# A graph network on one core: VectorE's compares and weighings with at most one tensor from SBUF, and ScalarE making the sort's values

**Profiler page.** How to read it: one execution, slowest core, us unless ns; L and a number is a source line. 1 busy time by engine, 2 the same in 40 slices (tenths; PEclk the granted TensorE clock), 3 DMA queues, 4 the chain that set the end, 5 groups by cost and what they waited for, 6 DMA issues and landing times. The chain is left out here.

```text
span 3920.0 us, 48070 instructions
## 1 busy us (share of the span) xinstructions
PE 2635.7 (67%) x16220; PEld 2424.7 (62%) x16220; DVE 2323.5 (59%) x5265; ACT 1074.9 (27%) x3071; POOL 2849.0 (73%) x2436
## 2 busy tenths in 40 slices
PE   1355655656777877777737777777777777777774
PEld 0355555645666767767726666666666666666664
DVE  8777777776655555554525555555556555555555
ACT  2000000000111111111104444444444444444444
POOL 4788777776577777777757777767777777777773
PEclk9777777877898989888957888888888888888887
DMA  6233333332477775665554332333323323333326
GB/s 159 63 62 55 58 54 48 56 52 53 55 84 88 84 91 83 82 80 81 77 94 104 71 71 66 67 67 69 67 63 72 70 64 67 67 66 71 67 57 165
DMA packets 304555, 290.84 MB, mean 74 GB/s; under 512 B 74187, under 2 KB 265736, under 8 KB 304074
## 3 DMA queue, kind: packets, MB, share of 16 engines
q0 software_dynamic: 77568, 160.16, 26.2%
q1 hardware_dynamic: 221252, 123.12, 15.4%
q10 hardware_dynamic: 5488, 4.45, 0.4%
HBM read 254.97 MB, written 34.23 MB: 74 GB/s over the span
## 5 line engine op out<-in xcount | busy, mean ns | idle before, releaser
L592 POOL DMA_INDIRECT rows<-h_table,srcT x1198 | 1435.6, 1198 | 490.5 <-issue 407.8
L597 POOL DMA_INDIRECT rows<-msg_table,srcT x1198 | 1373.9, 1147 | 485.2 <-issue 372.6
L1435 PE MATMUL ps<-selbuf,xbuf 128*128 128x256 f32 x2912 | 845.5, 437 | 430.3 <-DVE selbuf L1125 411.9
L1435 PEld LDWEIGHTS ps<-selbuf,xbuf 128*128 128x128 f32 x2912 | 596.8, 218 | 529.9 <-issue 447.7
L1401 PE MATMUL ps<-select,rows 128*128 128x128 f32 x4792 | 742.5, 308 | 269.3 <-DMA rows<-h_table,srcT 209.0
L1401 PEld LDWEIGHTS ps<-select,rows 128*128 128x128 f32 x4792 | 707.3, 222 | 311.5 <-DMA rows<-h_table,srcT 227.9
L1420 PE MATMUL ps<-table,obuf 128*128 128x128 f32 (+1 forms) x5824 | 815.1, 297 | 4.3 <-DVE obuf L1107 4.3
L1420 PEld LDWEIGHTS ps<-table,obuf 128*128 128x128 f32 x5824 | 780.8, 214 | 6.1 <-DVE obuf L1107 5.7
L687 ACT COPY xbuf<-ps 128x387 f32<-128x387 f32 (+2 forms) x434 | 225.2, 519 | 1918.5 <-PE ps L1420 1914.5
L1107 DVE TENSOR_TENSOR obuf<-slo_all,pcol 128x384 f32<-128x384 bf16 (+2 forms) x868 | 482.9, 597 | 13.3 <-PE ps L1420 13.1
L1088 DVE SCALAR_TENSOR_TENSOR select<-iota_c,dstW,select 128x128 f32<-128x128 f32 x1173 | 331.6, 345 | 234.1 <-ACT select L748 234.0
(11 more groups left out here) (206 smaller groups left out, 2024.0 us busy)
## 6 DMA issues: line engine op xcount, KB each, us to landing
slo_all<-slo_tab SPq DMA_DIRECT2D x182, 128.0 KB
slo_all<-slo_tab SPq DMA_DIRECT2D x238, 96.0 KB
rows<-h_table,srcT POOLq DMA_INDIRECT x1198
rows<-msg_table,srcT POOLq DMA_INDIRECT x1198
late<-ad_row SPq DMA_DIRECT2D x85, 128.0 KB, 3.3
msg_table<-msgb SPq DMA_DIRECT2D x98, 66.0 KB
table<-msg_table SPq DMA_DIRECT2D x14, 451.5 KB, 7.0
h_table<-table SPq DMA_DIRECT2D x7, 896.0 KB, 4.6
```

The costliest lines, as they stand in the source:

```text
L592: pool.indirect_dma_start(out=rows[:, s % 2, j, 0:D], out_offset=None, in_=h0_table, in_offset=bass.IndirectOffsetOnAxis(ap=srcT[:, s, j:j ...
L597: pool.indirect_dma_start(out=rows[:, s % 2, j, :], out_offset=None, in_=msg_table, in_offset=bass.IndirectOffsetOnAxis(ap=srcT[:, s, j:j ...
L1435: last = t.matmul(ps_acc, lhsT=x_of(layer, n)[:, i, 0:D], rhs=sel_of(layer, n)[:, i], start=(b == 0), stop=(b == NBK - 1))
```

**Starting point.**

| what | value |
|---|---|
| time, median of 3 | 3904.22 us (3895.34 to 3911.43) |
| the profiled execution's own time | 3922.53 us |
| its span | 3920.0 us |
| TensorE (PE) matmuls busy | 2635.7 us (67%) |
| VectorE (DVE) busy | 2323.5 us (59%) |
| ScalarE (ACT) busy | 1074.9 us (27%) |
| GpSimd (POOL) busy | 2849.0 us (73%) |
| `make_o` compares, L1107 (two tensors in SBUF), DVE | 482.9 us, 868 of them |
| `weigh_group`, L1088, DVE | 331.6 us, 1173 of them |
| `weigh_chunk`, L1125, DVE | 308.5 us, 728 of them |
| `make_sel` compares, L1116, DVE | 222.3 us, 182 of them |
| `select_group` compares, L1079, DVE | 196.9 us, 276 of them |

**Reference program.**

```python
edge_index = jnp.stack([src, dst])
h = jnp.maximum(_layernorm(x, axis=-1), 0.0)
# layer 0
self_conv = h @ w_s
agg = segment_sum((h @ w_n)[src], dst)
x = x + relu(self_conv + agg)
h = jnp.maximum(_layernorm(x, axis=-1), 0.0)
# layer 1
att = sigmoid(h[src] @ W_att[:d] + h[dst] @ W_att[d:] + b_att)
aggregated = segment_sum((h[src] @ W_msg + b_msg) * att, dst)
gi = aggregated @ W_ih.T + b_ih
gh = h @ W_hh.T + b_hh
r, z = sigmoid(i_r + h_r), sigmoid(i_z + h_z)
n = tanh(i_n + r * h_n)
h_new = (1.0 - z) * n + z * h
x = x + gamma * (h_new - mean) * rsqrt(var + BN_EPS) + beta   # mean, var over the nodes
```

**Change tried.** The constant rows of numbers that VectorE compares with stand in PSUM where the other operand is a tensor in SBUF (`ps_iota_r`, `ps_iota_b`, `ps_one`, `ps_ends`, and in layer 1 `ps_iota_c` and `ps_iota_d`). The other compares become one `tensor_scalar` per tile, in which the second operand is a scalar per partition: 4 or 5 instructions in place of one in `select_group` and `make_sel`. The products that make the sort's values (`edge_v`) move to ScalarE, as 74 small copies with a scale per partition for each of the 14 groups, which read `edge_s`, a copy of the scalars that VectorE makes. ScalarE also clears `agg` for each node block in place of VectorE. The check of the sort's counts, which was made in slot `SYNC`, moves to just behind the chunk of that slot (not shown: each engine's own lines for it).

```diff
@@ -231,10 +232,18 @@
         ps_c = ps[:, 5, P:2 * P]
         ps_h = ps[:, 6, 0:P]
         ps_m = ps[:, 6, P:P + W0]
+
         ps_before = ps[:, 7, 0:NBK]
-        ps_total = ps[:, 7, 64:64 + NBK]
-        ps_rows = ps[0:64 + NBK, 7, P:2 * P]
-        ps_dcol = ps[:, 7, 2 * P:2 * P + NBK]
+        ps_dcol = ps[:, 7, 0:NBK]
+        ps_total = ps[:, 7, 52:52 + NBK]
+        ps_rows = ps[0:64 + NBK, 7, 104:104 + P]
+        ps_iota_b = ps[:, 7, 232:232 + NBK]
+        ps_ends = ps[:, 7, 284:284 + NBK]
+        ps_one = ps[:, 7, 336:337]
+        ps_iota_r = ps[:, 7, 340:340 + P]
+
+        ps_iota_c = ps[:, 7, 0:P]
+        ps_iota_d = ps[:, 7, P:P + GW]
         ps_gen = ps[:, 5, 0:P]
         ps_g1 = [ps[:, 5 + c, :] for c in range(2)]
         ps_w = ps[:, 6, :]
...
@@ -671,13 +680,25 @@
             bad = act.value_load(bad_i[0:1, 0:1], min_val=0, max_val=1)
             general(0, bad)
 
-            def keep_sort(g, part):
-                if part == 0:
-                    act.wait_ge(half_mm, 2 * g + 2)
-                    if g:
-                        act.wait_ge(slo_out, 16 * g)
-                    nc.scalar.copy(rowsT[0:64 + NBK, :], ps_rows).then_inc(sort_kept, 1)
-                    nc.scalar.copy(rows_b[:], ps_rows[0:NBK, :]).then_inc(sort_kept, 1)
+            def keep_sort(g):
+                act.wait_ge(half_mm, 2 * g + 2)
+                if g:
+                    act.wait_ge(slo_out, 16 * g)
+                nc.scalar.copy(rowsT[0:64 + NBK, :], ps_rows).then_inc(sort_kept, 1)
+                nc.scalar.copy(rows_b[:], ps_rows[0:NBK, :]).then_inc(sort_kept, 1)
+
+            def sort_values(g, h, part):
+                t0, t1 = (0, HALF) if h == 0 else (HALF, TW)
+                mid = (t0 + t1) // 2
+                act.wait_ge(place_kept, g + 1)
+                if g or h:
+                    act.wait_ge(half_mm, 2 * g + h)
+                for t in range(t0, mid) if part == 0 else range(mid, t1):
+                    for q in range(2):
+                        last = nc.scalar.activation(edge_v[:, t - t0, 64 * q:64 * q + NBK], hotb[:, :, t], ACT.Copy,
+                                                    scale=edge_s[:, q, t:t + 1])
+                if part:
+                    last.then_inc(half_ready, 1)
 
             def keep_x(layer, n):
                 act.wait_ge(x_done[layer], n + 1)
...
@@ -691,7 +712,9 @@
                 nc.scalar.copy(h0T[:, m % 2], ps_t).then_inc(n0_h0T, 1)
 
             def std0(m):
+                k = NODES[0][m][1]
                 act.wait_ge(n0_var, m + 1)
+                nc.scalar.copy(agg[:, block_cols(k)], zeros[:])
                 nc.scalar.activation(nst[:, m % 2, 8:9], nst[:, m % 2, 7:8], ACT.Sqrt, bias=eps[:, 0:1]
                                      ).then_inc(n0_std, 1)
 
...
+                g, part = divmod(u, SORT_EVERY)
+                if g < NG and part == 7:
+                    keep_sort(g)
                 for n in chunks_at(0, u):
                     keep_x(0, n)
+                    if n == SYNC_CHUNK:
+                        act.wait_ge(flag_b, 5)
+                        bad_b = act.value_load(bad_i[0:1, 1:2], min_val=0, max_val=1)
+                        general(1, bad_b)
                 if (m := at(0, u, 1)) is not None:
                     std0(m)
+                if g < NG and part in (1, 2, 4, 5):
+                    sort_values(g, part // 4, (part - 1) % 3)
 
             act.wait_ge(flag_b, 5)
             bad1 = act.value_load(bad_i[0:1, 2:3], min_val=0, max_val=1)
...
@@ -814,8 +840,9 @@
             dve.wait_ge(consts, 7)
             v_.tensor_copy(iota_c[:], small_i[:, 0:P])
             v_.tensor_scalar(iota_d[:], small_i[:, 0:GW], 1.0, None, ALU.add)
-            v_.tensor_scalar(iota_r[:], small_i[:, 0:P], 1.0, None, ALU.add)
-            v_.tensor_copy(iota_b[:], small_i[:, 0:NBK])
+            v_.tensor_scalar(ps_iota_r, small_i[:, 0:P], 1.0, None, ALU.add)
+            v_.tensor_copy(ps_iota_b, small_i[:, 0:NBK])
+            v_.memset(ps_one, 1.0)
             v_.tensor_scalar(jbase[:], small_i[:, 0:TPB], float(STRIDE), None, ALU.mult)
             v_.tensor_copy(blkbase[:], small_i[:, GW:GW + NB])
             v_.tensor_scalar(rowbase[:], rr_i[:, 0:1], float(P), None, ALU.mult)
...
@@ -1076,16 +1103,16 @@
                 if s:
                     dve.wait_ge(sums_part[0][g], s)
                 of = dstP[:, s - (NP - 1), j0:j1] if s >= NP - 1 else dstW[:, s, j0:j1]
-                v_.tensor_tensor(select[:, j0:j1], of.unsqueeze(2).to_broadcast([P, j1 - j0, P]),
-                                 iota_c[:].unsqueeze(1).to_broadcast([P, j1 - j0, P]), ALU.is_equal
-                                 ).then_inc(sel_ready[0][g], 1)
+                for j in range(j0, j1):
+                    last = v_.tensor_scalar(select[:, j], iota_c[:], of[:, j - j0:j - j0 + 1], None, ALU.is_equal)
+                last.then_inc(sel_ready[0][g], 1)
 
             def weigh_group(v):
                 s, g, j0, j1 = group_tiles(v)
                 dve.wait_ge(gate_ready[g], s + 1)
                 for j in range(j0, j1):
                     of = dstP[:, s - (NP - 1), j:j + 1] if s >= NP - 1 else dstW[:, s, j:j + 1]
-                    last = v_.scalar_tensor_tensor(out=select[:, j], in0=iota_c[:], scalar=of, in1=select[:, j],
+                    last = v_.scalar_tensor_tensor(out=select[:, j], in0=ps_iota_c, scalar=of, in1=select[:, j],
                                                    op0=ALU.is_equal, op1=ALU.mult)
                 last.then_inc(sel_ready[1][g], 1)
 
@@ -1104,8 +1131,8 @@
                     dve.wait_ge(x_done[layer], n - 1)
                 w = len(chunk_buckets(layer, n)) * P
                 for h in range(2):
-                    last = v_.tensor_tensor(obuf[:, n % 2, h, 0:w], slo_all[:, n % 4, 0:w],
-                                            pcol[:, h:h + 1].to_broadcast([P, w]), ALU.is_equal)
+                    last = v_.tensor_scalar(obuf[:, n % 2, h, 0:w], slo_all[:, n % 4, 0:w],
+                                            pcol[:, h:h + 1], None, ALU.is_equal)
                 last.then_inc(o_ready[layer], 1)
 
             def make_sel(n):
@@ -1113,16 +1140,16 @@
                 dve.wait_ge(dcol_ready, n // CPG[0] + 1)
                 if n > LAG[0]:
                     dve.wait_ge(scattered[0], n - LAG[0])
-                v_.tensor_tensor(sel_of(0, n)[:, 0:len(b)],
-                                 dcol[:, n // CPG[0], b[0]:b[-1] + 1].unsqueeze(2).to_broadcast([P, len(b), GW]),
-                                 iota_d[:].unsqueeze(1).to_broadcast([P, len(b), GW]), ALU.is_equal
-                                 ).then_inc(sel_done[0], 1)
+                for i, q in enumerate(b):
+                    last = v_.tensor_scalar(sel_of(0, n)[:, i], iota_d[:], dcol[:, n // CPG[0], q:q + 1],
+                                            None, ALU.is_equal)
+                last.then_inc(sel_done[0], 1)
 
             def weigh_chunk(n):
                 dve.wait_ge(gates_done, n + 1)
                 for i, b in enumerate(chunk_buckets(1, n)):
                     to = sel_of(1, n)[:, i]
-                    last = v_.scalar_tensor_tensor(out=to, in0=iota_d[:], scalar=dcol[:, n // CPG[1], b:b + 1],
+                    last = v_.scalar_tensor_tensor(out=to, in0=ps_iota_d, scalar=dcol[:, n // CPG[1], b:b + 1],
                                                    in1=to, op0=ALU.is_equal, op1=ALU.mult)
                 last.then_inc(sel_done[1], 1)
 
@@ -1133,29 +1160,30 @@
 
             def sort_hot(g):
                 own(v_.tensor_tensor(hotb, code_all[:, g].unsqueeze(1).to_broadcast([P, NBK, TW]),
-                                     iota_b[:].unsqueeze(2).to_broadcast([P, NBK, TW]), ALU.is_equal))
+                                     ps_iota_b.unsqueeze(2).to_broadcast([P, NBK, TW]), ALU.is_equal))
 
             def sort_scan(g):
                 settle()
                 own(v_.tensor_tensor_scan(place.rearrange("p b t -> p (b t)"),
-                                          ones[:, 0:1].to_broadcast([P, NTB]),
+                                          ps_one.to_broadcast([P, NTB]),
                                           hotb.rearrange("p b t -> p (b t)"), 0.0, ALU.mult, ALU.add))
                 settle()
                 if g:
                     dve.wait_ge(place_mm, g)
                 own(v_.tensor_copy(sort_ends[:, 1:NBK + 1], place[:, :, TW - 1]))
+                v_.tensor_copy(edge_s[:, 0], slo1_all[:, g])
+                v_.tensor_copy(edge_s[:, 1], d1_all[:, g])
                 settle()
                 v_.tensor_tensor(sort_counts[:], sort_ends[:, 1:NBK + 1], sort_ends[:, 0:NBK], ALU.subtract
                                  ).then_inc(place_kept, 1)
 
             def sort_places(g):
                 dve.wait_ge(place_mm, g + 1)
-                own(v_.tensor_tensor(sort_ends[:, 0:NBK], ps_before, sort_ends[:, 0:NBK], ALU.subtract))
```

(103 more changed lines are left out.)

4 lines of the change are left out of this document (removed).

**Forecast.** The prediction took GpSimd's gathers, with the idle time before them 97% of the span, to bound the kernel. From 3904 us it took 400 for less stretching and added 80 for waits on TensorE: about 3580 us, range 3450 to 3740.

**After the run.** Run time went down by 5.4%.

The kernel after takes 3693.7 us (median, 3691.8 to 3699.1), the one before 3907.8 us in the same session: a ratio of 0.9456, 95% interval 0.9426 to 0.9486, so 5.4% faster. The spans of the two profiled executions differ by 3920.0 - 3697.4 = 222.6 us.

What follows compares the result with a forecast made beforehand.

Steps and rivals of the forecast that it cites:

- VectorE holds GpSimd off while it reads two tensors from SBUF: Gathers beside VectorE instructions with two SBUF tensors: these stretch them, about 300 + 240 = 540 us of the path.
- The one-source compares keep half of their blocking: Plain compares made one-source: may still hold GpSimd off, half their share counted; about 140 of the 540 us left.
- 140 of 540 us of stretching: Both layers' gathers: stretching left after the change, with half the plain compares' share counted; a gain near 400 us.
- What is taken off the gathers is taken off the time, less 80 us: Both layers: near 400 us off the gathers shortens the kernel, with 80 us given back for waits on TensorE's buffers.
- TensorE fills up to 85 to 95%, and the gathers wait more for its buffers: The two dense stretches, a sixth shorter: TensorE 85 to 95% busy, gathers wait for its buffers more often; 80 us back.
- ScalarE's copies fit into its idle time: The sort's values on ScalarE: the added small copies fit its idle time, no time added.
- the way to 3960 us that the prediction named: Layer 0: ScalarE's 74 copies per group and split compares delay its chain, one-source compares block fully; slower, chance 0.05.

**Why the prediction was right, and where it missed.**

The forecast was 3580 us, in a range from 3450 to 3740; 3693.7 us came out, with the direction as forecast, and two thirds of the gain (-214 us in place of -324). The mechanism that was named, VectorE holding GpSimd off, is real, but it made only a part of the gain, and the rule by which gathers were turned into time failed. That the time still lies in the range is partly luck: a cause that the prediction did not have, the length of VectorE's compares, made most of layer 1's gain.

**What the time is made of.** The span is 222.6 us shorter. 67 us come from layer 0 behind the sort, where nothing but GpSimd's gathers sets the pace: their mean fell from 1068 to 978 ns with hardly a wait for TensorE (4.9 us of 800 before, 0.9 after), and putting only the plain compares back to two-tensor instructions gave 60 of the 67 us back, with the gathers at 1074 ns. 81 us come from layer 1, and there the main cause is another: the bucket compares (`make_o`) became shorter, 428 ns in place of 549. With their old length and yet only one tensor from SBUF, that layer took about 50 us more, although its gathers were then the shortest of all, 944 ns; the second SBUF tensor of the compares made some 12 us, that of the weighings some 18 (23 by the ratios of the times), both hardly more than two executions differ by. 69 us come from the sort's part of layer 0; putting back its constants in SBUF alone lost 10 us there, making its values on VectorE alone 19, and the other 40 were not taken apart. The three plain compares (`make_o`, `make_sel`, `select_group`) together are the main cause: put back alone as two-tensor instructions they took the kernel from 3693.7 to 3815.3 us, about half of the whole gain, by the gathers in layer 0 and mostly by their own length in layer 1.

**VectorE holds GpSimd off while it reads two tensors from SBUF: right.** With the weighings' constants back in SBUF, VectorE's instructions kept their length (343 and 346, 473 and 476 ns), and layer 1's gathers grew from 1152 to 1225 us; with the sort's constants back in SBUF, layer 0's grew from 1168 to 1300 us. The clearest case is the sort's scan, 4.17 us long in every kernel: with both tensors in SBUF the gather beside it took 3.83 us in each of the 14 groups, with the constant in PSUM no gather beside it took more than 0.95 us, and with the constant back in SBUF it was 3.83 us again, 14 times. The Trainium skill has the same in "SBUF — State Buffer", section "SBUF: two separate sides": an instruction of VectorE with two SBUF inputs contends with one of GpSimd that reads SBUF, and the later of the two waits. The trace agrees, with these gathers of 3.83 us beside the scan that reads two tensors from SBUF, and of 0.94 us beside the one that reads one from PSUM.

**The one-source compares keep half of their blocking: too careful.** The prediction left 140 of 540 us of stretching for them. Over 945 ns, the median of a gather, the means of 975 and 962 leave (30 + 17) x 1.198 = 56 us. They still block somewhat: with layer 1's bucket compares as two-operand instructions with one operand in PSUM, its gathers had a mean of 944 ns, with the one-source form 962. For one instruction of the same size the one-source form is shorter (428 against 549 ns at 384 columns), which the Trainium skill, "VectorE: DVE Perf Modes", section "The perf-mode tier table", puts down to a mode for one source in SBUF that uses both read ports. The lengths agree with it: from 384 to 512 columns the old form grew from 549 to 684 ns and the one-source form from 430 to 499, half as much. Where one instruction had to be split into four or five, the form won no time of VectorE: `make_sel` took 222.3 us before and 221.1 after, and `select_group` grew from 196.9 to 259.9 us.

**What is taken off the gathers is taken off the time, less 80 us: this step failed.** The prediction added up busy and idle time of the gathers to 97% of the span, and took that for a bound. That sum holds for any engine with little work beside one kind of instruction; it says nothing of what the idle time is. The gathers became 490 us shorter, 90 more than forecast, and their waits for a buffer that TensorE frees grew from 195 to 489 us; all in all 268 us were given back, and not 80. What a microsecond of gathers is worth depends on the stretch: behind the sort in layer 0 nearly all of it (with the plain compares back as two-tensor instructions 64 us of gathers there and 60 us of time), in the sort's part 10 to 20 us of 132 us (the sort's constants back in SBUF), in layer 1 some 18 of 73 us for the weighings and 12 of 50 for the second tensor of the compares.

**TensorE fills up to 85 to 95%, and the gathers wait more for its buffers: the first wrong, the second right.** The waits grew, but TensorE stayed 72% busy in layer 1. With half of its matmuls with the table left out, the kernel after took 2.2% less and the one before 4.1% less, and in the kernel after the gathers still waited 400 us for it. So the number of its matmuls is mostly not what they wait for; as the clock of the other matmuls fell with it, the run does not say what less load at an unchanged clock would do. The traces show a round: TensorE's products, ScalarE's gates, VectorE's weighings and compares, and TensorE again, which stood idle for VectorE's weighed bucket matrices for 411.9 us before and 383.6 us after, in 124 waits each. VectorE's compares are a part of this round, and so their length counts, a term that the prediction did not have: 55 us more of bucket compares on VectorE in layer 1 made about 50 us of time. Moving the first step of the node update behind the weighings and compares of its slot in VectorE's list took about 24 us off the kernel after, at the edge of the noise, and 54 us off the one before. What closes the round now, and whether a third gather buffer would cover it, was not tried.

**The clock.** The same 16220 matmuls kept TensorE busy for 2635.7 us before and for 2533.6 us after, with a granted clock of 0.833 and 0.864. So the matmuls themselves became faster too; what made the clock rise, and how much of the gain that is, no run separates. It may be much: in layer 1, with half of the matmuls with the table left out, the stretch took 1728 us in the kernel after at a clock of 0.80, and 1714 us in the kernel before at 0.85, so the change won nothing there.

**ScalarE's copies fit into its idle time: right.** With the products that make the sort's values back on VectorE the kernel took 3715.1 us, no faster. A slower layer 0 by ScalarE's list, the way to 3960 us that the prediction named, did not come.

**What to carry to other kernels.**

Before a shorter instruction of a busy engine is booked as time, split that engine's idle time, stretch by stretch, into the part that is its own and the part in which it waits for others. Here, where it waited for another engine at all, most of what was won came back as a longer wait; where it did not, the gain was one to one.

A constant row or column that VectorE reads beside an SBUF tensor cost nothing more from PSUM, and left GpSimd free. Where the second operand is one number per partition for the whole instruction, the one-source form was the better one even where GpSimd does not matter, as it was also shorter. Where it splits one instruction into four or five, VectorE's own time did not fall, and the form pays only by what it leaves to GpSimd.

**What the runs showed of the hardware.**

- Blocking runs together. The weighings alone stretched layer 1's gathers by 73 us and the second tensor of the compares alone by 50, but both, in the kernel before, by 1373.9 - 1131.2 = 243 us. The weighings were put back beside one-source compares, so this compares sizes and is no clean sum. In the kernel before they stand back to back, and this gather ran beside them:

```profile
2519.90 0.87 DVE L1125 SCALAR_TENSOR_TENSOR selbuf<-iota_d,dcol,selbuf 128x256 f32<-128x256 f32 x2
...
2520.70 1.39 DVE L1088 SCALAR_TENSOR_TENSOR select<-iota_c,dstW,select 128x128 f32<-128x128 f32 x5
2520.71 3.13 POOL L597 DMA_INDIRECT rows<-msg_table,srcT  x1 [0.30 <-issue]
...
2522.01 1.02 DVE L1107 TENSOR_TENSOR obuf<-slo_all,pcol 128x384 f32<-128x384 bf16 x2
```

```profile
2613.13 2.90 PE L1463 MATMUL ps<-selbuf,xbuf 128*128 128x256 f32 x6 [3.59 <-DVE selbuf L1152]
2618.17 1.46 PE L1463 MATMUL ps<-selbuf,xbuf 128*128 128x256 f32 x6
```

  It is likely one reason, too, why leaving out half of the matmuls with the table won so little in the kernel after: from 2000 us on, the clock of the rest fell from 0.88 to 0.80.
